# Loading the input a second time features first, normalising it on GpSimd, and keeping two more output groups in SBUF

## The diff under test

The input also comes as `x_t`, turned on the host for each pair to features first, and is loaded into the place that h had. VectorE still takes mean and variance from x rows first, and GpSimd makes reciprocal deviation and shift from them. TensorE spreads these per-node numbers over all partitions by four transposes of a broadcast column, in the middle of the second projection of the pair before; ScalarE copies the result into `rstd_shift` (token `A`). GpSimd multiplies by it and adds (token `T`, four operations a pair; for the second graph of the first pair VectorE does it), and ScalarE and VectorE apply the relu while they split the result into high and low (token `H`). The eight transposes of h go. Statistics run one pair further ahead, one iteration more stands outside the loop, and the first loads are ordered anew. SBUF gains room by a smaller `dynamic_dma_scratch_size`; 13 groups of `out` stay in SBUF instead of 11, so 3 instead of 5 are stored and loaded back.

```diff
-WORK, SUMS, OUTS, SQUARE, ADJ, SMALL = 0, 24 * KB, 40 * KB, 128 * KB, 132 * KB, 134 * KB + 32
+WORK, SUMS, OUTS, SQUARE, ADJ, SMALL = 0, 24 * KB, 40 * KB, 144 * KB, 148 * KB, 150 * KB + 32
...
-    x_in, h = x1_in[:, 0:2], x1_in[:, 2:4]
+    x_in = x1_in[:, 0:2]
+    hT_raw = x1_in[:, 2:4].rearrange("f s n -> f (s n)").rearrange("f (k g n) -> f k g n", k=KC, g=2)
...
+    rstd_shift = place("rstd_shift", [128, 2, 2, N], OUTS + 88 * KB)
...
-    PE_ORDER = """I0 H1' O0'
+    PE_ORDER = """I0 O0'
                   I1 Q0
                   I2 W4' W5' W6' W7' Q1
                   I3 Q2
                   I4 Q3
                   I5 O1'
                   I6 W0 W1 W2 W3 V0
-                  I7 H0 V1"""
+                  I7 V1"""
 
     ACT_ORDER = """H1' C6' E0
                    C7' E1
                    C0 Q0 O1' V1' E2
-                   Q1 C1 E3
+                   A Q1 C1 E3
                    Q2 C2 E4
                    Q3 C3 E5
-                   C4 A0 O0 E6
-                   A1 V0 C5 H0 E7"""
+                   C4 O0 E6
+                   V0 C5 H0 E7"""
 
     DVE_ORDER = """R7' L0 H1' B0
                    R0 L1 X0' B1
-                   L2 R1 Q0 O1' N0 B2
-                   R2 L3 Q1 N1 B3
-                   M R3 L4 Q2 B4
+                   L2 R1 Q0 O1' B2
+                   R2 L3 Q1 N0 B3
+                   R3 L4 Q2 N1 B4
                    R4 Q3 L5 B5
-                   L6 R5 X1' B6
+                   L6 R5 M X1' B6
                    O0 R6 L7 H0 B7"""
 
-    POOL_ORDER = "P7' D1' P0 P1 P2 P3 G P4 D0 P5 P6"
-
-    SP_ORDER = "K1' X J Z1' Y0' Z0 K0 Y1'"
-    AHEAD = {"sp": dict(X=2, J=1, K=1), "pe": dict(Q=1, V=1, H=2), "act": dict(Q=1, V=1, H=2, A=2, K=1),
-             "dve": dict(Q=1, H=2, N=2, M=2), "pool": dict(G=2, D=1)}
-
-    START = {("act", -2): "U0 A0 A1 H0", ("act", -1): "H1' U1 U2 U3 U4 U5 Q0 Q1 U6 U7 Q2 Q3 A0 A1 K V0 H0",
-             ("act", 0): "V1' H1' E0 E1 C0 Q0 E2 Q1 C1 E3 Q2 C2 E4 Q3 C3 E5 C4 A0 O0 E6 A1 V0 C5 H0 E7",
-             ("dve", -2): "N0 N1 M U0 H0", ("dve", -1): "H1' U1 U2 U3 U4 U5 N0 N1 Q0 Q1 U6 Q2 U7 M Q3 H0",
-             ("sp", 0): "K1' X J Z1' Y0' Z0 W K0 Y1'",
+    POOL_ORDER = "P7' D1' P0 P1 P2 T0 P3 T2 P4 T1 P5 T3 D0 P6 G"
+
+    SP_ORDER = "K1' X J T Z1' Y0' Z0 K0 Y1'"
+    AHEAD = {"sp": dict(X=3, T=2, J=1, K=1), "pe": dict(Q=1, V=1, B=2), "act": dict(Q=1, V=1, H=2, A=2, K=1),
+             "dve": dict(Q=1, H=2, N=3, M=3, T=2), "pool": dict(G=3, D=1, T=2)}
+
+    START = {("act", -2): "A U0 H0", ("act", -1): "H1' U1 U2 U3 U4 U5 Q0 Q1 A U6 U7 Q2 Q3 K V0",
+             ("act", 0): "V1' H0' H1' E0 E1 C0 Q0 E2 A Q1 C1 E3 Q2 C2 E4 Q3 C3 E5 C4 O0 E6 V0 C5 H0 E7",
+             ("dve", -2): "N0' N1' M' T1 T3 U0 H0", ("dve", -1): "H1' U1 N0' N1' M' U2 U3 U4 U5 Q0 Q1 U6 Q2 U7 Q3",
+             ("dve", 0): """H0' H1' N0' N1' M' L0 B0 L1 B1 R0 L2 R1 Q0 B2 R2 L3 Q1 N0 B3 R3 L4 Q2 N1 B4
+                           R4 Q3 L5 B5 L6 R5 M B6 O0 R6 L7 H0 B7""",
+             ("pe", -2): "B", ("pe", -1): "Q0 Q1 B Q2 Q3 V0 V1",
+             ("pool", -2): "G' T0 T2", ("pool", -1): "G' T0 T2 T1 T3",
+             ("pool", 0): "G' D0' D1' P0 P1 P2 T0 P3 T2 P4 T1 P5 T3 D0 P6 G",
+             ("sp", -2): "X U",
+             ("sp", 0): "K1' X J T Z1' Y0' Z0 W K0 Y1'",
...
-    Q_BANK, V_BANK, O_BANK, H_BANK = (1, 2, 0, 1), (1, 0), (2, 2), (2, 1)
+    Q_BANK, V_BANK, O_BANK, STATS_BANK = (1, 2, 0, 1), (1, 0), (2, 2), 0
...
-        with engine.Fori(2, PAIRS - 2) as i:
+        with engine.Fori(2, PAIRS - 3) as i:
             body(i)
-        for i in (PAIRS - 2, PAIRS - 1, PAIRS):
+        for i in (PAIRS - 3, PAIRS - 2, PAIRS - 1, PAIRS):
...
         sp.dma_start(x_in[:], x[0:2].rearrange("g n f -> n g f")).then_inc(x_loaded, 16)
-        for n, w in enumerate(weights):
-            if n >= 3:
-                sp.wait_ge(w_split, 2 * (n - 2))
-            sp.dma_start(raw_weights(n), w.rearrange("(k p) f -> p k f", p=128)).then_inc(w_loaded[n], 16)
+        sp.dma_start(hT_raw[:], xT[0]).then_inc(xT_loaded, 16)
+
+        def load_weight(n):
+            sp.dma_start(raw_weights(n), weights[n].rearrange("(k p) f -> p k f", p=128)).then_inc(w_loaded[n], 16)
+
+        for n in range(3):
+            load_weight(n)
...
-                        sp.wait_ge(h_transposed, 2 * PAIRS)
+                        sp.wait_ge(*((bn_done, 2 * PAIRS), (hT_split, 2 * PAIRS))[half])
                         sp.dma_start(x1_in[:, 2 * half:2 * half + 2], x1_dram[2 * half:2 * half + 2].rearrange("g n f -> n g f")).then_inc(x1_loaded[half], 16)
+                elif token == "U":
+                    sp.wait_ge(w_split, 2)
+                    load_weight(3)
...
+                elif token == "T" and not (isinstance(j, int) and j == 0):
+                    wait(sp, hT_split, 2 * j)
+                    sp.dma_start(hT_raw[:], xT[bass.ds(j, 1)].rearrange("a f k g n -> f (a k) g n")).then_inc(xT_loaded, 16)
                 elif token == "X" and not (isinstance(j, int) and j == 0):
-                    wait(sp, h_ready, 2 * j)
+                    wait(sp, bn_done, 2 * j)
                     sp.dma_start(x_in[:], x[bass.ds(2 * j, 2)].rearrange("g n f -> n g f")).then_inc(x_loaded, 16)
...
-                    wait(pool, h_ready, 2 * j)
+                    wait(pool, stats_turned, j)
...
+                elif token == "T":
+                    g = k % 2
+                    part = rstd_shift[:, k // 2, g].unsqueeze(1).to_broadcast([128, KC, N])
+                    if k < 2:
+                        wait(pool, xT_loaded, 16 * (j + 1))
+                        wait(pool, stats_spread, j + 1)
+                        nc.gpsimd.tensor_tensor(hT_raw[:, :, g], hT_raw[:, :, g], part, ALU.mult).then_inc(hT_scaled, 1)
+                    else:
+                        wait(pool, hT_scaled, of_pool(j, 2 * j + g + 1))
+                        nc.gpsimd.tensor_tensor(hT_raw[:, :, g], hT_raw[:, :, g], part, ALU.add).then_inc(hT_shifted, 1)
...
                 elif token == "A":
-                    wait(act, shift_ready, j + 1)
-                    wait(act, h_transposed, 2 * (j - 1) + k + 1)
-                    nc.scalar.activation(h[:, k], x_in[:, k], ACT.Relu, bias=shift[:, k:k + 1],
-                                         scale=rstd[:, k:k + 1]).then_inc(h_ready, 1)
+                    wait(act, stats_turned, j + 1)
+                    wait(act, hT_shifted, of_pool(j, 2 * j))
+                    if isinstance(j, int) and j == 1:
+                        act.wait_ge(first_shifted, 1)
+                    nc.scalar.activation(rstd_shift[:].rearrange("p s g n -> p (s g n)"), bank[:, STATS_BANK],
+                                         ACT.Copy).then_inc(stats_spread, 1)
                 elif token == "H":
-                    wait(act, h_transposed, 2 * j + k + 1)
-                    nc.scalar.activation(hT_hi[:, :, k], bank[:, H_BANK[k]].rearrange("p (c n) -> p c n", n=N),
-                                         ACT.Copy).then_inc(hT_hi_ready, 1)
+                    if isinstance(j, int) and j == 0 and k == 1:
+                        act.wait_ge(first_shifted, 1)
+                    else:
+                        wait(act, hT_shifted, of_pool(j, 2 * j + k + 1))
+                    wait(act, v_projected, 2 * (j - 1) + k + 1)
+                    nc.scalar.activation(hT_hi[:, :, k], hT_raw[:, :, k], ACT.Relu).then_inc(hT_hi_ready, 1)
...
+                elif token == "T":
+                    part = rstd_shift[:, k // 2, 1].unsqueeze(1).to_broadcast([128, KC, N])
+                    if k == 1:
+                        dve.wait_ge(xT_loaded, 16)
+                        dve.wait_ge(stats_spread, 1)
+                        nc.vector.tensor_tensor(hT_raw[:, :, 1], hT_raw[:, :, 1], part, ALU.mult).then_inc(first_scaled, 1)
+                    else:
+                        dve.wait_ge(first_scaled, 1)
+                        nc.vector.tensor_tensor(hT_raw[:, :, 1], hT_raw[:, :, 1], part, ALU.add).then_inc(first_shifted, 1)
...
                     wait(dve, hT_hi_ready, 2 * j + k + 1)
-                    nc.vector.tensor_tensor(hT_lo[:, :, k], bank[:, H_BANK[k]].rearrange("p (c n) -> p c n", n=N),
-                                            hT_hi[:, :, k], ALU.subtract).then_inc(hT_split, 1)
+                    nc.vector.scalar_tensor_tensor(out=hT_lo[:, :, k], in0=hT_raw[:, :, k], scalar=0.0, in1=hT_hi[:, :, k],
+                                                   op0=ALU.max, op1=ALU.subtract).then_inc(hT_split, 1)
...
+        def spread_stats(j):
+
+            wait(pe, shift_ready, j + 1)
+            wait(pe, v_copied, 2 * (j - 1))
+            if isinstance(j, int) and j <= 2:
+                wait(pe, stats_spread, j)
+            for n in range(4):
+                last = nc.tensor.transpose(bank[:, STATS_BANK, N * n:N * n + N],
+                                           (rstd, shift)[n // 2][:, n % 2:n % 2 + 1].to_broadcast([N, 128]), ident[:])
```

(49 more changed lines are left out.)

## What the kernel has to compute

```python
def _layernorm(x, axis=-1, eps=1e-05):
    m = jnp.mean(x, axis=axis, keepdims=True)
    v = jnp.var(x, axis=axis, keepdims=True)
    return (x - m) / jnp.sqrt(v + eps)
...
h = jnp.maximum(_layernorm(x, axis=-1), 0.0)
x = x + _L0_gnn_ref(h, adj, adj, L0_gnn_Wq, L0_gnn_Wk, L0_gnn_Wv, L0_gnn_Wo)
#   16 heads of 32: softmax(q k^T * 512 ** -0.5 + 2 adj) v, then Wo
h = jnp.maximum(_layernorm(x, axis=-1), 0.0)
x = x + _L1_gnn_ref(h, adj, L1_gnn_router_w, L1_gnn_router_b, L1_gnn_expert_w, L1_gnn_bn_gamma, L1_gnn_bn_beta)
#   W = expert_w[argmax(mean(h) @ router_w + router_b)], out = adj @ h @ W,
#   relu(batch norm of out over the rows of its expert)
return x
```

## The kernel as it stood

| | before |
|---|---|
| time, median of 3 runs | 1413.42 us (1412.14 to 1414.27) |
| the profiled execution's own time | 1412.66 us |
| its span, first to last instruction | 1410.9 us |
| TensorE busy | 1372.9 us (97%) |
| VectorE, ScalarE, GpSimd busy | 1122.8, 998.9, 444.3 us |
| share of TensorE in the chain of waits | 92% |
| granted TensorE clock, mean | 0.988 |
| bytes moved by DMA | 228.26 MB |
| loads of `outs` from `out_dram` | 5 of 1024 KB, 12.1 us each to landing |

### One profiled run, no edit

The page is one execution under the profiler, slowest core; times in us unless marked ns, Lnnn a source line. Parts: engine busy times, 40 slices in busy tenths (PEclk is TensorE's granted clock), DMA queues, the critical chain, the costliest instruction groups (busy, mean ns, idle before and its releaser), DMA issues.

```text
span 1410.9 us, 38122 instructions
## 1 busy us (share of the span) xinstructions
PE 1372.9 (97%) x11138; PEld 1226.5 (87%) x11139; DVE 1122.8 (80%) x2697; ACT 998.9 (71%) x3153; POOL 444.3 (31%) x532
## 2 busy tenths in 40 slices
PE   7899999999999999999999999999979999999997
PEld 6899999999999999999999999999967888888776
DVE  5778888888888888888888888888788777777697
ACT  4677777777777777777777777777786666665397
POOL 0232332333333233332333323333233444544200
PEclk9899999999999999999999999999989999999999
DMA  6956655566666665556666665555744442222899
GB/s 197 254 152 161 163 145 138 138 149 156 159 155 156 161 156 145 138 138 153 156 158 156 157 161 152 145 138 138 178 110 154 143 138 77 91 84 71 278 402 373
DMA packets 141992, 228.26 MB, mean 162 GB/s; under 512 B 18548, under 2 KB 34932, under 8 KB 141940
## 3 DMA queue, kind: packets, MB, share of 16 engines
q1 hardware_dynamic: 133540, 211.12, 55.1%
q10 hardware_dynamic: 8400, 16.52, 3.1%
HBM read 88.10 MB, written 38.80 MB: 90 GB/s over the span
## 4 chain that ended last, share of the span: by engine, by line
PE 92%; DVE 2%; DMA 1%; issue 1%; ACT 1%; ACTq 1%; DVEq 0%; POOL 0%; SPq 0%; POOLq 0%
PE bank L51 50%; PE out_ps L51 12%; PE probT_ps L477 9%; PE scores_ps L474 5%; PE o_ps L496 5%; PE z_even_ps L1030 2%; PE z_odd_ps L1030 2%; PE bank L537 2%; PE out_ps L1102 1%; PE router_ps L1040 1%; PE z_even_ps L1094 1%; PE back_ps L1102 1%; PE z_odd_ps L1094 1%; DMA x_in<-in_x 0%; ACT sums L869 0%
## 5 line engine op out<-in xcount | busy, mean ns | idle before, releaser
L51 PE MATMUL bank<-w_hi 128*128 128x256 f32 (+1 forms) x2560 | 561.9, 312 | 3.7 <-DVE w_hi L454 2.2
L346 ACT ACTIVATE prob<-logits,neg_max 128x128 f32<-128x128 f32 x1024 | 398.4, 392 | 145.1 <-DVE neg_max L410 143.5
L306 POOL TENSOR_TENSOR prob<-prob,norm 128x512 f32<-128x512 f32 x256 | 266.4, 1041 | 712.6 <-DVE norm L421 712.6
L51 PEld LDWEIGHTS bank<-w_hi 128*128 128x128 f32 x2560 | 417.3, 192 | 36.4 <-issue 15.5
L51 PE MATMUL bank<-w_hi,w_lo 128*128 128x256 f32 x1024 | 290.2, 283 | 0.0
L405 DVE SCALAR_TENSOR_TENSOR logits<-scores_ps,adj 128x512 f32<-128x512 f32 x256 | 176.7, 690 | 86.0 <-PE scores_ps L474 82.8
L477 PE MATMUL probT_ps<-ident,prob 128*128 128x128 f32 x1016 | 222.8, 294 | 0.0
L474 PE MATMUL scores_ps<-stack 96*128 96x128 f32 x1024 | 207.9, 290 | 14.4 <-issue 4.6
L474 PEld LDWEIGHTS scores_ps<-stack 96*128 96x128 f32 x1024 | 200.6, 207 | 21.8 <-issue 8.0
L51 PEld LDWEIGHTS bank<-w_hi,w_lo 128*128 128x128 f32 x1024 | 196.6, 192 | 0.0
L353 ACT ACTIVATE probT<-probT_ps 128x512 f32<-128x512 f32 x256 | 151.3, 591 | 61.2 <-PE probT_ps L477 59.8
(11 more groups left out here) (149 smaller groups left out, 2327.2 us busy)
## 6 DMA issues: line engine op xcount, KB each, us to landing
stack<-qk SPq DMA_DIRECT2D x762, 128.0 KB, 2.3
x_in<-in_x SPq DMA_DIRECT2D x32, 512.0 KB, 3.5
x_res<-in_x SPq DMA_DIRECT2D x64, 256.0 KB, 3.0
x_dram<-x_res SPq DMA_DIRECT2D x64, 256.0 KB, 2.9
x_in<-x_dram SPq DMA_DIRECT2D x32, 512.0 KB, 3.7
y<-outs ACTq DMA_DIRECT2D x15, 1024.0 KB, 11.8
out_dram<-outs SPq DMA_DIRECT2D x20, 256.0 KB, 2.1
outs<-out_dram SPq DMA_DIRECT2D x5, 1024.0 KB, 12.1
```

Of the source, the lines that this page charges most:

```text
L51: last = nc.tensor.matmul(out, a, b, start=(n == 0), stop=(n == len(terms) - 1))
L306: nc.gpsimd.tensor_tensor(prob[:, slot], prob[:, slot], norm[:, slot].unsqueeze(2).to_broadcast([N, R, N]), ALU.mult).then_inc(normed, 1)
L346: last = nc.scalar.activation(prob[:, slot, r], logits[:, slot, r], ACT.Exp, bias=neg_max[:, slot, r:r + 1], accum_out=row_sum[:, slot, r: ...
```

## A guess before measuring

TensorE was taken to set the pace in the attention loop, busy for all 400 us. Terms 14 + 2.5 - 1 gave some 16 us off 1413.4, about 1398 us, range 1389 to 1409.

## Timing with the edit

Change in run time: +1.5%.

The changed kernel takes 1433.85 us (median of 4 runs, 1433.46 to 1435.14) against 1413.85 us for the kernel before in the same rounds: a ratio of 1.015, 95% interval 1.0136 to 1.0164. It is slower by 20 us, 1.5%.

A forecast was written before the change was run, and what follows sets the result against it.

The forecast's parts named there:

- no lasting new wait: Attention loop: TensorE busy all 400 us, the other engines have room, so no lasting new wait was expected.
- GpSimd's room: Loop: GpSimd gains four operations on 512 elements, 1.04 us each, and had idled 3.48 us before such a one.
- The gain of the transposes: Loop: one 0.44 us burst of four transposes replaces two, saving 0.44 us in each of 32 pairs, 14 us.
- V's copy: Second projection: new transposes at about 527.9 need second V copied, from 526.97 for 0.59 us; 0.3 us to spare.
- The last stage: End: DMA full, ScalarE busy 29.15 of 30 us; two groups fewer loaded back, 2.1 MB, gain 2 to 3 us.
- The start: Start: turned input loaded ahead of the weights, two GpSimd passes join the first chain; 1 us lost.
- The strongest way to the other side: Every pair: late V copy, spread, GpSimd passes stall TensorE about 0.8 us; 32 waits, 26 us, about 1424 us; slower 0.08.

## Afterwards

### Why the prediction was wrong

**The main cause.** The change was slower because VectorE's moments collide with GpSimd. The diff moved these seven tiny operations to just behind the reciprocal that releases GpSimd's next pass, and set a new GpSimd pass behind that one. Two scalings on two elements per partition then took 0.80 and 1.27 us instead of 0.17 and 0.16, each ending with the GpSimd instruction beside it; the following reciprocal, GpSimd's next pass and TensorE's next scores came late in nearly every pair. With the moments put one token earlier, ahead of the reciprocal, and nothing else changed, the kernel took 1402.95 us instead of 1433.85, and TensorE was busy for all 400 us of the stretch from 300 to 700 again (393.24 in the changed kernel).

**The step that failed** is the sentence that no lasting new wait was to be expected in the loop. It priced GpSimd's four new passes by GpSimd's own idle time, and that was enough for GpSimd: with all four of them in place the kernel ran at 1402.95 us. What was not priced is what a longer busy stretch of GpSimd does to VectorE. The move of the moments is in the diff, a short token from one line to another, and the prediction does not speak of it. In the kernel before they took 0.94 us in all (first and last of the seven):

```profile
533.19 0.15 DVE L64 TENSOR_TENSOR mean_sum<-bn 128x2 f32<-128x2 f32 x1
...
533.97 0.16 DVE L450 SCALAR_TENSOR_TENSOR var_eps<-mean_diff,m 128x2 f32<-128x2 f32 x1
```

That is inside the 3.48 us (531.02 to 534.50) in which GpSimd stood idle, the stretch from which the forecast read GpSimd's room. In the changed kernel the moments took 2.84 us.

**The gain of the transposes was right.** The forecast took 0.44 us from each of 32 pairs, 14 us, by replacing two bursts of four transposes with one. With the moments moved, the loop was 14.2 us shorter than before (975.7 against 989.9 us, 0.46 us for each of the 31 pairs between the two marks), and the new burst took the forecast 0.44 us. That kernel was 10.6 us faster than the kernel before in the same rounds, and not 16; the last stage and the start, below, make the difference.

**V's copy** was named as tight, 0.3 us to spare. It did come late (27 waits, 6.5 us), and copying V earlier alone brought the changed kernel from 1433.85 to 1422.09 us. But with the moments moved as well there was nothing left to gain (1402.5 against 1402.95 us), and with the moments moved alone the wait was gone. So the two waits are not two causes: VectorE's delay also makes ScalarE late, and V's copy with it. ScalarE idled 227.7 us for VectorE's row maxima in the changed kernel and 165.7 with the moments moved; and with GpSimd's last new pass put behind its next pass over the probabilities, the chain of waits ran from the moments over VectorE and ScalarE to V's copy. Why the earlier copy alone is worth as much as 11.8 us was not taken apart.

**The last stage** was to gain 2 to 3 us from two loads fewer; it lost 2.1 us (84.8 to 86.9), so this term failed too. In the five kernels that store three groups, which have the same code in their last stage, it took 84.9 to 87.4 us in one execution each, never less than before. With five groups stored again, in the kernel with the moments moved, the stage was as long (87.2 against 87.4 us): the number of groups did not decide its length. What did stays open. The issue of the first store of y took 3.96 us instead of 0.45, and ScalarE stood for 3.24 us of it; but with V's copy moved alone the store stood 3.96 us as well, and the stage took 84.9 us.

**The start** was to lose 1 us and lost 2.8. TensorE's first projection begins 2.76 us later. Timelines of TensorE, before and changed:

```profile
13.24 0.47 PE L51 MATMUL bank<-w_hi 128*128 128x256 f32 x2 [1.50 <-DVE w_hi L454]
```
```profile
16.00 0.77 PE L51 MATMUL bank<-w_hi 128*128 128x256 f32 x2 [6.66 <-DVE w_hi L499]
```

TensorE sits idle for 6.66 us in front of it, until VectorE has split the normalised input. VectorE's two added passes for the second graph and its split of the first weight now stand in one row ahead of that, and they meet GpSimd's two passes for the first graph. VectorE before; VectorE and GpSimd in the changed kernel:

```profile
9.65 1.23 DVE L392 TENSOR_TENSOR w_lo<-logits,w_hi 128x1024 fp32r<-128x1024 f32 x1 [2.16 <-ACT w_hi L331]
```
```profile
10.81 1.64 DVE L484 TENSOR_TENSOR x_in<-x_in,rstd_shift 128x512 f32<-128x512 f32 x1
12.38 2.28 DVE L428 TENSOR_TENSOR w_lo<-logits,w_hi 128x1024 fp32r<-128x1024 f32 x1
```
```profile
10.12 1.78 POOL L342 TENSOR_TENSOR x_in<-x_in,rstd_shift 128x512 f32<-128x512 f32 x1 [1.48 <-ACT rstd_shift L407]
11.98 1.59 POOL L345 TENSOR_TENSOR x_in<-x_in,rstd_shift 128x512 f32<-128x512 f32 x1
```

The split takes 2.28 us instead of 1.23, VectorE's second pass 1.64 us (its first took 0.69), and GpSimd's passes 1.78 and 1.59 us against 1.29 in the loop: both engines are held here. How much of the 2.8 us this makes is not shown, since no run took the start apart.

**The strongest way to the other side** was told as three late arrivals in every pair, 1424 us: V's copy, the spread statistics and GpSimd's passes. The direction came true (1433.85 us), but not by these three: the first was a consequence of the moments' delay, and the other two did not bind, since with all of them in place and only the moments moved the kernel took 1402.95 us. That its size came as near as it did was luck.

### What to carry to other kernels

When work moves to GpSimd, ask not only whether GpSimd has the time but which VectorE instructions will run beside it, and read the order of tokens for those that now start together. A short VectorE operation of the kinds held here (a scaling by a constant, or one with two inputs in SBUF) can cost what the GpSimd instruction beside it has left to run; put it where GpSimd is idle, here ahead of the instruction that releases GpSimd. Where removing either of two waits helps, and removing both helps no more than removing the one, look for the one delay behind both.

### What the runs showed of the hardware

An operation on two elements per partition, 0.16 us alone, took 1.27 us beside a GpSimd pass of 1.29 us and 0.37 us beside one of 0.39 us, while a reduction of 512 elements kept its 0.69 us inside a GpSimd pass. GpSimd's new passes on 512 elements took 1.29 us, not the 1.04 us of its passes over the probabilities that the forecast had taken. The issue of one 1 MB store from ScalarE took between 0.45 and 4.68 us at the same place of the last stage; where it took 3.7 us or more, ScalarE stood still for 3 to 4 us of it.
